# Two attention layers and their feed-forwards on one core: 8-wide heads scored twice in row tiles, 64-wide heads scored in paired row tiles and divided after the values

### Which function is being tuned?

```python
x = x + L0_xattn(layernorm(x), ctx)          # 1 head
# L0_ffn: 16 heads of 8
scores = einsum('bqhd,bkhd->bhqk', q, k) * HEAD_DIM ** -0.5
out    = einsum('bhqk,bkhd->bqhd', softmax(scores), v)
x = _ln(src + out @ Wo + bo)
x = _ln(x + moe(x))                           # 8 experts, F = 256, top 2 weigh
# L1_xattn: 16 heads of 64
attn = softmax(einsum('bhid,bhjd->bhij', q, k) * DIM_HEAD ** -0.5)
out  = einsum('bhij,bhjd->bhid', attn, v) @ Wo + bo
# L1_ffn: 8 experts of 64 and a shared one, top 2 weigh
```

### What was edited?

Layer 0, 16 heads of 8: the heads are taken as four quads, r = 0 to 3, of four heads each. Head 4j + r lies in rows 32j to 32j + 32 of the array (`q0_masked` keeps its eight rows of the slot), so that four heads' scores are matmuls in four row tiles of 32 rows, into four banks. They are computed first with queries on partitions, only for the row maximum; the negated maxima go into a spare row of the queries by a transpose and an addition, the keys have ones in that row, and a second pass of scores, with keys on partitions, has the maximum already subtracted. One exp of 512 columns per head then writes what the values' matmul reads, without a transpose. The sums come from a column of ones in the values; the division is done on the transposed outputs. Layer 1, 16 heads of 64: the heads are taken as pairs in two row tiles of 64 rows, their probabilities are not divided; the reciprocals of the sums are widened by GpSimd, transposed, and multiplied into the outputs. The ring has four banks and the scores have four; transposes and values use the ring. Each engine has its own order of stages, and part of layer 1's feed-forward and keys and values lie between the quads.

```diff
+BANKS, RING, TURNED_BUFS, H_BUFS = 4, 4, 8, 4
+    for g in range(-1, last + 1):
+        if g >= 0:
+            turned("pe", g, 0)
+            exps(g, 1)
+        part(SOFT, g - 2, "i1", None)
+        if g >= 0:
+            turned(SOFT, g, 0)
+            part(ELEM, g, "r1", "dx")
+            part("pool", g, "r1", None)
+        part(ELEM, g - 2, "vo", "vx")
+        if 0 <= g < last:
+            scores(g + 1)
+        if g < last:
+            largest(g + 1, 0)
+            largest(g + 1, 1)
+            exps(g + 1, 0)
+        if g >= 0:
+            turned("pe", g, 1)
+            turned(ELEM, g, 1)
+        part("pe", g - 1, "vo", "vx")
+        every(*behind.get(g, []))
+    near = {0: [("k1", 0), ("k1", 1)], 1: [("k1", 2)], 2: [("k1", 3)], 3: ["pick1", ("v1", 3)]}
+    far = {0: ["o1", "moments_xf", "x3b", "x1b"], 1: ["xfT", "gate1", ("f", 0), ("f", 1), ("f", 2)], 2: [("v1", 0), "top1", ("v1", 1), ("v1", 2)],
+           3: ["w1T", ("g", 0), ("g", 1)]}
+    for r in range(QUADS):
+        on("pe", ("q_scores", r))
...
+            on(ELEM, *(("m0", r * PER + j) for j in range(PER)))
+        every(*near[r])
+        on("pe", ("mt", r), ("k_scores", r))
+        on(ELEM, ("mt", r))
+        on(SOFT, *(("e0", r * PER + j) for j in range(PER)))
+        if r:
+            on("pe", ("ot", r - 1))
+            on(ELEM, ("ot", r - 1))
+        every(*far[r])
+    every(("v0o", QUADS - 1), ("ot", QUADS - 1), ("g", 2), "o0nT", ("g", 3), "o0", "moments_ln1", "wb1", "finish_ln1", "shared", "x1T", "gate0",
+          ("h", 0), ("h", 1), "pick0", ("h", 2), ("h", 3))
...
+                    def s1_part(p):
...
+                        for t in range(T):
+                            for a in range(2):
+                                q, k = score_operands(2 * p + a)
+                                ins = nc.tensor.matmul(banks[a][:, t, :], q[:, t * P:(t + 1) * P], k, start=True, stop=True)
...
+                    def q_scores(r):
...
+                        pe.wait_ge(masked, r + 1)
+                        for t in range(T):
+                            for j in range(PER):
+                                if r and t == 0:
+                                    pe.wait_ge(probs_ready, turn.nth_exp("e0", (r - 1) * PER + j))
+                                rows = slice(j * SLOT, (j + 1) * SLOT)
+                                ins = nc.tensor.matmul(score_bank[j][:, t, :], q0_masked[rows, r, t * P:(t + 1) * P], k0T[rows, :], start=True, stop=True)
+                                if t == T - 1:
+                                    ins.then_inc(scores_ready, 1)
+                    def mt_part(r):
+                        pe.wait_ge(max_ready, turn.nth_max("m0", r * PER + PER - 1))
+                        turn_over("mt", maxima[:, r], P, r)
+                    def k_scores(r):
+                        pe.wait_ge(*was_read("mt", r))
+                        for t in range(T):
+                            for j in range(PER):
+                                rows = slice(j * SLOT, (j + 1) * SLOT)
+                                ins = nc.tensor.matmul(score_bank[j][:, t, :], k0_spare[rows, r % 2, t * P:(t + 1) * P], q0_masked[rows, r, :],
+                                                       start=True, stop=True)
+                        ins.then_inc(shifted_ready, 1)
...
+                    def e0_part(n):
+                        if n % PER == 0:
+                            act.wait_ge(shifted_ready, n // PER + 1)
+                        turned_free(act, "L0", n)
+                        nc.scalar.activation(turned_tile("L0", n), score_bank[n % PER][:], ACT.Exp, scale=1.0).then_inc(probs_ready, 1)
...
+                    def m0_part(n):
+                        r, j = divmod(n, PER)
+                        at = j * SLOT + (r ^ 1) * HD0
...
+                        nc.vector.tensor_reduce(maxima[:, r, :, at], score_bank[j][:], axis=AXIS_X, op=ALU.max, negate=True).then_inc(max_ready, 1)
+                    def ot_part(r):
+                        of = arrived("ot", r)[:, 0:S].rearrange("p (t j c) -> p t j c", t=T, j=PER)
+                        then(nc.vector.reciprocal(o0_inv[:, r % 2], of[:, :, :, HD0]))
...
+                    def vo_part(p):
+                        of = arrived("vo", p)
+                        dve.wait_ge(invT_ready, p + 1)
+                        read(nc.vector.tensor_tensor(o1T[:, p, :], of[:, 0:S], invT[:, p % 2, :], ALU.mult))
```

More of the change, by code:

```diff
@@ L42 @@
 SLOT, PER = 32, 4
-G0 = H0 // PER
+QUADS = H0 // PER
 H1, HD1 = 16, 64
@@ L63 @@
           "w1T": ELEM, "wb1": ELEM, "shared": ELEM}
[L66 to L76, removed]
+LAST_STAGES = {"s1", "m1", "e1", "ta", "tb", "r1", "vo", "i1", "q1", "o1", "xfT", "gate1", "f", "g", "w1T", "wb1", "shared",
+               "moments_xf", "normal_xf", "x2b", "x3b", "top1", "pick1"}
@@ new lines, with full_turn, on, every @@
+ENGINES = ("pe", SOFT, ELEM, "pool")
+GROUPS = [("P", 0), ("P", 1), ("P", 2), ("X", 0)] + [("P", p) for p in range(3, PAIRS)]
+def full_turn():
+    order = {e: [] for e in ENGINES}
+    def on(engine, *stages):
+        order[engine] += [s if isinstance(s, tuple) else (s, 0) for s in stages]
+    def every(*stages):
+        for engine in ENGINES:
+            on(engine, *stages)
+    def scores(g):
+        kind, p = GROUPS[g]
+        on("pe", ("s1", p) if kind == "P" else "sx")
+    def largest(g, a):
+        kind, p = GROUPS[g]
+        if kind == "P" or a == 0:
+            on(ELEM, ("m1", 2 * p + a) if kind == "P" else "mx")
+    def exps(g, a):
+        kind, p = GROUPS[g]
+        if kind == "P" or a == 0:
+            on(SOFT, ("e1", 2 * p + a) if kind == "P" else "ex")
+    def turned(engine, g, a):
+        kind, p = GROUPS[g]
+        if kind == "P":
+            on(engine, (("ta", "tb")[a], p))
+        elif a == 0:
+            on(engine, "tx")
+    def part(engine, g, pair, single):
+        if 0 <= g < len(GROUPS):
+            kind, p = GROUPS[g]
+            if kind == "P":
+                on(engine, (pair, p))
+            elif single:
+                on(engine, single)
@@ L91, in full_turn @@
[L91 to L102, removed]
-    }
[L104 to L108, removed]
@@ L115, in full_turn @@
[L115 to L120, removed]
+        5: ["o0x", "moments_src"],
+        6: ["normal_src", "srcT"],
+        7: ["q0", ("masked_q", 0), "k0", ("masked_q", 1), "srcb"],
+        8: ["v0", ("masked_q", 2), ("masked_q", 3)],
+    }
+    every(("q1", 0), "moments_x", ("q1", 1), "moments_ctx", "x2b", "normal_x", "normal_ctx")
@@ new lines, in full_turn @@
+    scores(0)
+    every("moments_m1", "fill", ("q1", 2), "ctxT")
+    last = len(GROUPS) - 1
+    for g in range(-1, last + 1):
[19 more added lines that the diff above has]
+        every(*behind.get(g, []))
@@ L128, in __init__ @@
         self.first, self.last = first, last
[L129 to L150, removed]
-    def nth_read(self, name, i):
[L154 to L164, removed]
+        def kept(name):
+            if name == "fill":
+                return not last
+            return last if name in LAST_STAGES else first
@@ new lines, in __init__ @@
+        self.order = {e: [s for s in stages if kept(s[0])] for e, stages in full_turn().items()}
+        self.jobs = [s for s in self.order["pe"] if s[0] in READER]
+        self.evacuations = {e: [s for s in self.order[e] if READER.get(s[0]) == e] for e in (SOFT, ELEM)}
+        self.exps, self.maxima = ([s for s in self.order[e] if s[0] in names] for e, names in ((SOFT, ("e1", "ex", "e0")), (ELEM, ("m1", "mx", "m0"))))
+        self.groups = [g for g in GROUPS if (last if g[0] == "P" else first)]
@@ new lines, in __init__ @@
+        self.heads = []
+        for kind, p in self.groups:
+            self.heads += [("P", 2 * p), ("P", 2 * p + 1)] if kind == "P" else [("X", 0)]
+        if first:
+            self.heads += [("L0", h) for h in range(H0)]
+        elem = self.order[ELEM]
+        self.sums0, self.sums1 = ([s for s in elem if s[0] in names] for names in (("y", "wb0"), ("g", "wb1", "shared")))
+        self.moments = [n[len("moments_"):] for n, _ in elem if n.startswith("moments_")]
+        self.normals = [n[len("normal_"):] for n, _ in elem if n.startswith("normal_")]
@@ new lines, in __init__, with nth_exp, nth_max, nth_group @@
+        self.tops = [n for n, _ in elem if n in ("pick0", "top1")]
+        self.gates = [n for n, _ in elem if n in ("pick0", "pick1")]
+    def nth_read(self, name, i):
+        return self.evacuations[READER[name]].index((name, i)) + 1
+    def nth_exp(self, name, i):
+        return self.exps.index((name, i)) + 1
+    def nth_max(self, name, i):
+        return self.maxima.index((name, i)) + 1
+    def nth_group(self, kind, p):
+        return self.groups.index((kind, p))
+    def nth_head(self, kind, h):
+        return self.heads.index((kind, h))
@@ L167, in encoder_kernel, with values_of @@
+    def values_of(self, n):
+        kind, h = self.heads[n]
```

(88 more changed lines are left out.)

308 lines of the change are left out of this document (179 added, 129 removed).

### What does the profiler show before the change?

How to read it: one execution, slowest core, us unless ns; L and a number is a source line. 1 busy time by engine, 2 the same in 40 slices (tenths; PEclk the granted TensorE clock), 3 DMA queues, 4 the chain that set the end, 5 groups by cost and what they waited for, 6 DMA issues and landing times. The chain is left out here.

```text
span 989.4 us, 17049 instructions
## 1 busy us (share of the span) xinstructions
PE 888.0 (90%) x5440; PEld 683.3 (69%) x5440; DVE 671.4 (68%) x2194; ACT 584.8 (59%) x1728; POOL 215.7 (22%) x313
## 2 busy tenths in 40 slices
PE   4879999898998799997998979989999899999895
PEld 2657777776767577685776857767677777768664
DVE  3565788458795577855777658765788468785564
ACT  1454777436674466645767467663777538674661
POOL 2700152010520205102160013400152011510100
PEclk9999999999999989998999999999999899999998
DMA  3600000000000000000000000000000000000000
GB/s 79 166 1 1 11 1 1 1 7 9 0 0 0 7 9 0 0 0 16 0 0 0 6 10 0 0 0 6 10 0 0 0 6 1 1 2 1 7 1 6
DMA packets 18297, 9.07 MB, mean 9 GB/s; under 512 B 8688, under 2 KB 17408, under 8 KB 18240
## 3 DMA queue, kind: packets, MB, share of 16 engines
q1 hardware_dynamic: 18240, 8.46, 3.4%
HBM read 7.41 MB, written 1.05 MB: 9 GB/s over the span
## 5 line engine op out<-in xcount | busy, mean ns | idle before, releaser
L468 ACT ACTIVATE probs<-scores,neg_max 128x256 f32<-128x256 f32 x528 | 245.4, 475 | 44.1 <-DVE neg_max L615 43.5
L476 ACT ACTIVATE probsT<-turned 128x512 f32<-128x512 f32 x264 | 157.9, 598 | 103.5 <-PE turned L852 101.5
L615 DVE TENSOR_REDUCE neg_max<-scores 128x2 f32<-128x512 f32 x264 | 180.6, 684 | 49.9 <-PE scores L843 49.8
L623 DVE TENSOR_SCALAR probs<-probs,inv 128x256 f32<-128x256 f32 x528 | 183.4, 389 | 9.5
L852 PE MATMUL turned<-ident,probs 128*128 128x128 f32 x1056 | 166.0, 281 | 17.7 <-DVE probs L623 9.4
L852 PEld LDWEIGHTS turned<-ident,probs 128*128 128x128 f32 x1056 | 123.7, 143 | 72.1 <-issue 42.4
L843 PE MATMUL scores<-k1T,q 128*128 128x256 f32 x512 | 140.3, 398 | 7.1 <-ACT probs L468 5.8
L843 PE MATMUL scores<-k0T,by_head 128*128 128x256 f32 x512 | 137.0, 392 | 0.6 <-ACT v L462 0.6
L450 POOL TENSOR_SCALAR by_head<-q0T,head_mask 128x256 f32<-128x256 f32 x128 | 121.8, 968 | 28.2 <-DVE q0T L708 28.2
L843 PEld LDWEIGHTS scores<-k1T,q 128*128 128x128 f32 x512 | 93.6, 197 | 31.0 <-issue 10.1
L468 ACT ACTIVATION_READ_ACCUMULATOR probs<-scores,neg_max 128x1 f32 x528 | 108.7, 206 | 0.0
(11 more groups left out here) (170 smaller groups left out, 1071.9 us busy)
## 6 DMA issues: line engine op xcount, KB each, us to landing
x<-in_x SPq DMA_DIRECT2D x8, 128.0 KB, 2.2
w<-in_L_ffn_W SPq DMA_DIRECT2D x1, 1024.0 KB
out<-acc SPq DMA_DIRECT2D x8, 128.0 KB, 1.8
ctxt<-in_ctx SPq DMA_DIRECT2D x8, 96.0 KB, 2.0
wq<-in_L_xattn_Wq SPq DMA_DIRECT2D x1, 512.0 KB, 9.4
wo<-in_L_xattn_Wo SPq DMA_DIRECT2D x1, 512.0 KB, 9.4
wk<-in_L_xattn_Wk SPq DMA_DIRECT2D x1, 384.0 KB, 7.2
wv<-in_L_xattn_Wv SPq DMA_DIRECT2D x1, 384.0 KB, 8.5
```

The costliest lines, as they stand in the source:

```text
L468: nc.scalar.activation(probs[:, n % PROB_BUFS, t, :], score_bank[n % SCORE_BANKS][:, t, :], ACT.Exp, bias=neg_max[:, n % 4, t:t + 1], scal ...
L476: nc.scalar.activation(probsT[:, n % TURNED_BUFS], turn_bank[:], ACT.Copy).then_inc(turned_copied, 1)
L615: nc.vector.tensor_reduce(neg_max[:, n % 4, :], score_bank[n % SCORE_BANKS][:], axis=AXIS_X, op=ALU.max, negate=True).then_inc(max_ready, 1)
L623: ins = nc.vector.tensor_scalar(probs[:, n % PROB_BUFS, t, :], probs[:, n % PROB_BUFS, t, :], inv[:, n % 4, t:t + 1], None, ALU.mult)
```

### What were the times without the change?

| | before |
|---|---|
| time, median of 3 runs | 986.65 us (984.55 to 989.09) |
| the profiled execution | 989.4 us span, mean granted TensorE clock 0.964 |
| TensorE busy | 888.0 us (90%) |
| VectorE busy | 671.4 us (68%) |
| ScalarE busy | 584.8 us (59%) |
| GpSimd busy | 215.7 us (22%) |
| transposes of probabilities (L852), 1056 | 166.0 us busy |
| scores of 64-wide heads (L843), 512 | 140.3 us busy |
| exps (L468), 528 | 475 ns each, the next one starts about 0.45 us later |
| last exp of the turn that is shown | issued at 530.94 us of the span |

### What happened to the run time?

| | before | after |
|---|---|---|
| time, median | 987.87 us (984.55 to 989.32) | 1080.22 us (1078.22 to 1085.42) |
| the profiled execution | 989.4 us | 1078.0 us |
| mean granted clock | 0.964 | 0.893 |
| TensorE, VectorE, ScalarE busy | 888.0, 671.4, 584.8 us | 835.6, 535.1, 449.5 us |

A forecast was written before the change was run, and what follows sets the result against it. TensorE was taken to bound the score units; +3 us for quads, -1 for pairs and -5.5 for the tail gave about -3.5 us in each of seven turns, so 962 us, about 24 less, range 895 to 1030.

The forecast's parts named there:

- TensorE carried the units of the kernel before: Loop's 33 score units per sequence: TensorE nearly always busy, VectorE and ScalarE not; a whole turn takes 119.4 us.
- row tiles would overlap: Score matmuls: both narrow passes cost about 8.5 us instead of 17.0, wide scores about 9 instead of 17.5.
- about 22 less work a turn: TensorE, each turn: loses about 22 us of work, with 64 transposes gone and some 34 small ones added.
- a quad's chain takes 7.0 to 7.5 us: Narrow heads: maxima, transposed row and addition, second scores, exps and next scores in series; four quads make 29 us.
- interleaved work adds about 7 us to four quads: Narrow heads: four quads make 29 us, with interleaved projections 36.
- +3 for the quads: Narrow heads, each turn: quads with interleaved projections take 36 us where 16 units took about 33.
- a pair of wide heads takes 3.7 us where two units took 4.2: Wide heads: four exps, a copy, a product and a maximum chain to 3.7 us; pairs enter the sum as -1.
- the sum: Each of seven turns: +3 quads, -1 pairs, -5.5 tail, about -3.5 us; two outer parts nearly even.
- the tail loses 5.5 us: Tail, 43 us: about 5.5 us of feed-forward and key/value projections move under the quads' waits.
- The way named for the other side: TensorE idles within quads, its clock falls; units take 12 us a turn longer, about 1035 us; slower overall: chance 0.30.
- the range: Whole kernel's time: 895 to 1030 us around the forecast of 962 us.

The follow-up runs named there:

- the longer filling: Changed kernel with idle TensorE time filled by useless matmuls at first sizes (40, 18, 20, 22): 1096.57 us; with another order of interleaved work too, 1107.61 us.
- the shorter one: Changed kernel with fewer useless matmuls in idle TensorE time (12, 11, 12, 13 at four places, none ahead of xan): 1049.30 us, ratio 1.0636.

### Why was the prediction wrong?

The main cause: the narrow heads are scored twice, and the four maxima between the two passes make each group of four heads (a quad) a serial chain of 7.9 us over the four score banks, with other work in series to it: the four quads took 10.5, 16.9, 8.7 and 8.5 us. The stretch of the narrow heads, from their first scores to the end of their last exp, grew from 33.8 to 44.65 us a turn. With the first pass and its maxima left out, all else in the same order, the kernel took 961.6 us in its one run, instead of 1080.2 (987.9 before the change). Two other runs show what lies within the loss. With only the order of the interleaved projections, norms and feed-forward jobs changed, so that more of them run while VectorE takes maxima, it took 1034.5 us; the granted clock of the narrow stretch rose with it, from 0.89 to 1.00. With part of TensorE's idle time filled by useless matmuls, so that its mean granted clock was 0.952 instead of 0.893, it took 1049.3 us. The gains are not to be added: without the first pass the other order brought only from 961.6 to 959.2 us. How much of the clock's gain overlaps with the other two was not measured.

Point by point (a turn has three stretches: the wide heads, the narrow heads, and the tail from the last narrow exp to the next wide scores):

- That TensorE carried the units of the kernel before, and that row tiles would overlap: right. 64 narrow first scores in 32-row tiles took 4.6 us busy, where 64 full ones had taken 17.0, and 512 wide scores in 64-row tiles took 72.6 us instead of 140.3. The Trainium skill has a speedup for such tiles ("TensorE: Matmul & The Clock Gate", section "Measured speedup vs the span model"): 3.07 times for four tiles of 32 rows with 512 columns. The trace agrees that they overlap and has more, 17.0 / 4.6 = 3.7 times with 256 columns of float32, on busy time. But TensorE's busy time fell by only 52 us over eight sequences, 6.5 each, where the forecast had about 22 less work a turn. Part of the difference is that other matmuls ran at the lower clock: the experts' first projections were busy for 84.1 us instead of 73.0.
- That a quad's chain takes 7.0 to 7.5 us, four of them 29: nearly right, too short by 0.4 to 0.9. From a quad's first scores to the end of its exps it was 7.9 us, four times 32. The maxima (2.49 us for four) and the exps (2.06) were even shorter than forecast; what was undersized are the passes and handoffs, with 1.16 us from the first scores to the first maximum and 1.21 from the second scores to the first exp. With the other order one quad came to 7.0 us from its first scores to the next quad's, which then took 1.0 us longer.
- That interleaved work adds about 7 us to four quads, so that they end at 36: this is the step that failed, the "+3 for the quads". The stretch was 44.65 us, +10.9, and with 32 for the chains the interleaved work and the lower clock added nearly 13 instead of 7. The prediction gives no working for its 7, and does not go through each engine's own order. There layer 1's feed-forward stands behind a quad's second scores and ahead of the next first scores, and a norm stands ahead of four maxima: quad two took 16.9 us, 9.0 over its chain, of which 2.7 lie ahead of its maxima and 5.1 between the end of its exps and the next first scores. With the order changed alone the stretch came to 37.4 us. Each engine obeys its list; idle time elsewhere does not help a job that stands in the wrong place.
- That a pair of wide heads takes 3.7 us where two units took 4.2, 1 us a turn won: by these prices eight pairs would win 4 us, and the sum took 1. The pair itself was right at its best (three of them took 3.55 us from first scores to first scores, others 3.97 to 4.64), yet the stretch of the wide heads grew by 2.4 us in the turn shown and by 5.4 in the mean of seven turns (39.3 to 44.65). This is the second step that failed. At the stretch's end TensorE waited 2.9 us, until VectorE's product for an earlier pair freed a bank of the ring. That product stood behind the reciprocal of the last pair's sums, and the exps of that pair's second head behind three copies of the narrow keys on ScalarE (1.3 us), two of them new.
- That the tail loses 5.5 us: it lost 3.0 in the turn shown and 4.1 in the mean. Its work did go, but some of it had hidden other waits. The projections of wide keys and values had run while the norm ahead of the wide heads was computed: TensorE waited 0.42 us for that norm before the change and 5.86 after it, and the query projection behind it took 3.48 us instead of 1.99. And the first experts' matmuls took 6.40 us, at a granted clock of 0.57, after 2.96 us of waiting for another norm; in the turn shown of before they took 3.70, in its other turns 3.70 to 6.6.
- The way named for the other side, a lower clock in the quads, happened: 5 us with 1.90 us busy were followed by 5 us at a granted clock of 0.50, which is 1.2 GHz. Keeping the clock up with useless matmuls won 31 of the 92 us, 4.6 us a turn in its trace, where the forecast's other way had 12 us a turn in the units. It was given as an alternative to the sum; it came together with the misplaced work and the longer wide stretch, and so the range ended 50 us too low.

The rows of the clock, after the change (windows: stretch, length, busy PE, PEld, DVE, ACT, POOL, granted clock, DMA):

```profile
555.00:560.00 5.00, 1.90 (x20) 0.94 (x12) 3.85 (x8) 0.98 (x2) 2.31 (x4) 0.96 0.00 0
560.00:565.00 5.00, 3.83 (x22) 2.23 (x22) 0.92 (x4) 1.52 (x4) 0.00 (x0) 0.50 0.00 0
```

TensorE after the change, the wait at the end of the wide heads, the one ahead of the first experts' matmuls, and the one ahead of the wide heads' queries:

```profile
539.16 1.08 PE L1078 MATMUL ring<-ident,probs 128*128 128x128 f32 x4 [2.90 <-DVE o1T L818]
...
596.68 0.44 PE L989 MATMUL ring<-ident,x1f 128*128 128x128 f32 x2 [2.96 <-DVE x1f L725]
...
598.48 6.40 PE L1002 MATMUL ring<-x1T,w 128*128 128x256 f32 x16
...
622.39 0.69 PE L989 MATMUL ring<-ident,xan 128*128 128x128 f32 x2 [5.86 <-DVE xan L705]
624.81 3.48 PE L1002 MATMUL ring<-xaT,wq 128*128 128x256 f32 x8 [1.73 <-PEq L1238]
```

The last of these waits before the change:

```profile
570.20 0.44 PE L802 MATMUL ring<-ident,xan 128*128 128x128 f32 x2 [0.42 <-DVE xan L565]
572.35 1.99 PE L815 MATMUL ring<-xaT,wq 128*128 128x256 f32 x8 [1.72 <-PEq L968]
```

The Trainium skill has a rule for the clock ("TensorE: Matmul & The Clock Gate", section "What's actually happening"): the slow clock is the default, and activity lifts it. The trace agrees, with 0.50 and 0.57 in the stretches behind idle time, and so does the kernel with useless matmuls, whose first experts' matmuls took 3.70 us in place of 6.40.

Of the 47 us that remain over the kernel before when only the order is changed, the trace places most. It is of a run slower than the median (1044.55 us against 1034.51): its span is 53.1 us over that of before, of which 45.4 lie in the seven turns and 9.0 ahead of them. Five of its turns take 122.8 us, 5.1 more than the mean of before: narrow heads +3.5, wide heads +5.4, tail -3.7; the other two take 126.8 and 128.4. So the longer stretch of the wide heads is the largest part of the rest. What stays open is the cause of that stretch beyond its 2.9 us of waiting, which no run changed alone, and what the other order brings together with a well-sized filling.

### What carries over to other kernels?

Work taken from the busiest engine only pays if the chain that replaces it is shorter than what that engine needed: independent units in a software pipeline became four dependent rounds, each through TensorE, VectorE, TensorE, VectorE, TensorE and ScalarE, and every engine got idle time. Before such a change, write one round down row by row with a handoff at each change of engine, and put every interleaved job into each engine's list at the place where that engine waits in the round. Ask also of work that is moved away what it had hidden: with the projections gone from the tail, TensorE waited 5.86 us there for a norm instead of 0.42. And price TensorE's idle gaps twice, as the gap and as the slower clock behind it.

### What did the runs show of the hardware?

- Useless matmuls made a kernel 31 us faster: 1080.2 to 1049.3 us, granted clock 0.893 to 0.952.
- A matmul of float32 with 128 columns shows as two instructions and took about 0.23 us in a row (20 took 4.63 us, 12 took 2.84), where a transpose of the same size shows as one, four in 0.66 us with the pipeline's end.
- At the top of the loop TensorE had 1.3 to 1.7 us without an instruction; with the longer filling in its program it was 5.0 to 5.3 us in five turns, and with the shorter one 5.8 and 5.1 us in two turns and 1.3 to 1.7 in the others. No run says why.
- Four exps of 512 columns without sums took 2.06 us; one of 256 columns with its sum let the next start 0.45 us later, so a head's 512 columns cost 0.5 us in one form and 0.9 in the other.
